# Scalar engine: exponentials ahead of the first projection copy in the relative-attention stage

**Trace summary.** The page is one execution under the profiler, slowest core; times in us unless marked ns, Lnnn a source line. Parts: engine busy times, 40 slices in busy tenths (PEclk is TensorE's granted clock), DMA queues, the critical chain, the costliest instruction groups (busy, mean ns, idle before and its releaser), DMA issues. The chain is left out here.

```text
span 3336.9 us, 48214 instructions
## 1 busy us (share of the span) xinstructions
PE 2888.5 (87%) x15152; PEld 1787.3 (54%) x15153; DVE 1673.9 (50%) x5173; ACT 1337.4 (40%) x3503; POOL 355.2 (11%) x381
## 2 busy tenths in 40 slices
PE   4979999999986899996888827799899996999978
PEld 2535555555554576763555514566677773444434
DVE  2556666666665222225777685455111114667663
ACT  1025444444443233324777602222222223656654
POOL 0000001100001000004110001122000003212101
PEclk9679999999998899997999958999899997989989
DMA  8059000000001511101000000420110111000001
GB/s 152 13 167 349 17 9 9 9 5 5 9 9 64 194 33 33 33 29 58 14 18 1 1 3 16 164 80 27 57 32 31 33 30 49 18 9 17 1 12 33
DMA packets 117597, 153.70 MB, mean 46 GB/s; under 512 B 12615, under 2 KB 102299, under 8 KB 116923
## 3 DMA queue, kind: packets, MB, share of 16 engines
q1 hardware_dynamic: 77099, 94.91, 8.7%
q10 hardware_dynamic: 31120, 34.85, 4.1%
q0 software_dynamic: 9216, 21.84, 2.1%
HBM read 80.30 MB, written 71.26 MB: 45 GB/s over the span
## 5 line engine op out<-in xcount | busy, mean ns | idle before, releaser
L2864 ACT ACTIVATE a_e<-psum_banks 128x999 f32<-128x999 f32 x256 | 252.2, 1003 | 125.7 <-PE psum_banks L2794 123.0
L838 ACT ACTIVATE a_s<-a_s,a_neg_max 128x333 f32<-128x333 f32 x384 | 216.0, 564 | 196.1 <-DVE a_neg_max L878 196.0
L2029 PE MATMUL psum_banks<-f_w_up,f2b_x_t 128*128 x784 | 243.1, 464 | 0.7 <-ACT f2b_x_t L2049 0.6
L1284 ACT ACTIVATE a_s<-a_s,a_neg_max 128x205 f32<-128x205 f32 (+2 forms) x384 | 192.9, 507 | 23.7 <-DVE a_neg_max L1323 23.7
L878 DVE CUSTOM_DVE_ANT_0 a_s<-psum_banks,a_bias 128x333 f32<-128x333 f32 x384 | 178.2, 501 | 39.1 <-PE psum_banks L751 30.2
L2908 DVE TENSOR_REDUCE a_den<-a_e 128x4 f32<-128x1332 f32 x96 | 147.0, 1536 | 93.4 <-ACT a_e L2864 93.2
L762 PE MATMUL psum_banks<-ident,a_s 128*128 128x128 f32 (+1 forms) x1152 | 165.7, 281 | 30.5 <-ACT a_p_t L830 28.0
L2073 ACT ACTIVATE f0b_hid_t<-psum_banks,f0b_b_up 128x128 f32<-128x128 f32 x392 | 106.4, 382 | 208.2 <-PE psum_banks L2017 208.2
L2029 PEld LDWEIGHTS psum_banks<-f_w_up,f2b_x_t 128*128 128x128 f32 x784 | 146.9, 192 | 75.1 <-issue 3.8
L762 PEld LDWEIGHTS psum_banks<-ident,a_s 128*128 128x128 f32 (+1 forms) x1152 | 138.4, 147 | 87.5 <-ACT a_p_t L830 45.4
L2042 PE MATMUL psum_banks<-f_w_down,f0b_hid_t 128*128 x784 | 179.3, 382 | 3.1 <-ACT f0b_hid_t L2073 2.7
(11 more groups left out here) (394 smaller groups left out, 5233.2 us busy)
## 6 DMA issues: line engine op xcount, KB each, us to landing
x_rows_dram<-h_stream SPq DMA_DIRECT2D x1, 21504.0 KB, 65.1
y_rows_dram<-h_stream SPq DMA_DIRECT2D x1, 21504.0 KB, 128.3
f_w_up<-f_wgu_dram SPq DMA_DIRECT2D x8, 1408.0 KB, 12.5
f_w_up<-f_w_dram SPq DMA_DIRECT2D x8, 1024.0 KB, 10.2
f_w_down<-f_w_dram SPq DMA_DIRECT2D x8, 1024.0 KB, 11.4
f0b_x<-x_rows_dram ACTq DMA_DIRECT2D x49, 128.0 KB, 2.0
y_rows_dram<-f0b_y ACTq DMA_DIRECT2D x49, 128.0 KB, 1.7
f2b_x<-x_rows_dram ACTq DMA_DIRECT2D x49, 128.0 KB, 2.0
```

Of the source, the lines that this page charges most:

```text
L838: last = nc.scalar.activation(part, part, ACT.Exp, bias=neg_max[:, g % 2, t, x:x + 1], scale=-1.0, accum_out=row_sum[:, g % 2, t, x:x + 1])
L1284: nc.scalar.activation(part, part, ACT.Exp, bias=neg_max[:, g % 3, t, strip:strip + 1], scale=-1.0, accum_out=row_sum[:, t, at:at + 1]).th ...
L2029: last = nc.tensor.matmul(psum[:, u, 0:HALF], x_t[:, k, :], plan.w_up[:, bass.ds(e, 1), k, u * HALF:(u + 1) * HALF].rearrange("p a f -> p ...
L2864: nc.scalar.activation(e[:, g % 2, first:first + BANKS, :], psum[:, b:b + BANKS, 0:SEQ], ACT.Exp, scale=SCALE).then_inc(scores_drained, 1)
```

**Starting point.**

| | us |
|---|---|
| kernel before, median of 3 | 3338.72 (3331.32 to 3341.32) |
| profiled execution, its own time | 3338.72 |
| span of its profile | 3336.9 |
| PE busy over the span | 2888.5 (87%) |
| DVE busy | 1673.9 (50%) |
| ACT busy | 1337.4 (40%) |

**Reference program.**

```python
q = (x @ Wq).reshape(b, n, h, d).transpose(0, 2, 1, 3)
kv = x @ Wkv
k, v = jnp.split(kv, 2, axis=-1)          # reshaped to heads like q
dots = jnp.einsum('bhid,bhjd->bhij', q, k) * scale
dots = dots + _rel_bias(rel_emb, n)[None]
attn = jax.nn.softmax(dots, axis=-1)
out = jnp.einsum('bhij,bhjd->bhid', attn, v)
return out.transpose(0, 2, 1, 3).reshape(b, n, h * d) @ Wo + bo
```

**Modification.** In ScalarE's program of the stage, the copy of a third's first beside item is moved from before the third's exponentials (and the router's small exponential) to behind them. The order on TensorE and VectorE stays.

```diff
                 for g in range(STEPS):
                     for t, items in enumerate(thirds(g)):
-                        for item in items[:1]:
-                            drain_beside(item)
                         if g < LAST:
                             exponentials(g, t)
                         n, c = divmod(g, PAIRS)
                         if 1 <= n < NS and (c, t) == (6, 0):
                             router.act_exp(act, n - 1)
+                        for item in items[:1]:
+                            drain_beside(item)
                         if 1 <= g <= LAST:
                             for j in (2 * t, 2 * t + 1):
                                 drain_transposed((g - 1, j // NT, j % NT))
```

**Forecast.** TensorE was taken to set the stage's pace, busy 757.39 of 815 us. Some 9 us lost a sequence, taken as 5 us net, times 8 sequences, gave 40 us: about 3381 us, range 3350 to 3408.

**Effect.** Slower: a run takes 1.2% more time than it did.

| | us |
|---|---|
| kernel before, median of 4 | 3338.41 |
| kernel after, median of 4 | 3378.30 (3369.03 to 3383.21) |
| ratio after / before | 1.0119, 95% interval 1.0091 to 1.0148 |
| profiled execution of after, its own time and span | 3371.02 and 3369.2 |

The change made the kernel slower by about 40 us.

A forecast was written before the change was run, and what follows sets the result against it.

The forecast's parts named there:

- TensorE paces the stage: In this stage TensorE is busy 757.39 of 815 us, so the change counts only where it moves a matmul's start.
- The price of an ordinary first third: ScalarE's q copy waits for the bias pass and two exponentials of 0.56 us; the v fill moves about 1.4 us.
- The price where VectorE is late: Bias pass ends near 620.1, so the q copy moves to about 621.3 and the next fill comes 3.1 us later.
- The gross loss: Five first thirds lose 1 to 3 us each, two or three other thirds about 1 us: some 9 us a sequence.
- the roughly 1 us allowed for such a place: Two or three thirds of a sequence other than first thirds were expected to lose about 1 us.
- The net: VectorE catching up and absorbed old waits leave 5 us a sequence, times 8 sequences, 40 us.
- The other outcome that the prediction allowed for: Exponentials start about 0.5 us earlier; a third of TensorE's 57.6 idle us returns, about 3320 us; chance faster 0.07.
- The price of a pair of exponentials: The two ScalarE exponentials now ahead of the copy were taken at 0.56 us each.

**Why the prediction was right.**

Main cause, shown: TensorE waited for the one PSUM bank through which all side work goes (projections to q, k and v, transposed inputs and the like, here called beside items), which ScalarE now frees only after two exponentials. Each step of the stage has three thirds; in five of the eight first thirds of a sequence TensorE fills q, does transposes and then fills a second item into that bank. Before, the kernel took 3338.41 us, and 3337.93 us when timed together with the kernels named here. With the copy moved in first thirds alone it took 3378.56 us, the whole loss; with it moved in all other thirds alone 3335.83 us, no loss. With the changed order kept and the second item of each first third filled into another, idle bank it took 3320.07 us. The control with that bank and the old order took 3321.51 us, so of the 58 us that the bank gains under the changed order about 42 are what the order had cost.

Point by point:

- That TensorE paces the stage, so that only its idle time counts, held. It was busy 757.39 us in the body of the stage before and 756.08 after, and its idle time there grew from 57.6 to 88.9 us; the stage, from first to last exponential, went from 821.1 to 852.7 us.
- The price of an ordinary first third was given as 1.4 us. The v fill began 0.70 us after the transposes ahead of it began before, and 2.09 us after, 1.39 us later; TensorE idled 1.27 us for the copy of q. Waiting for VectorE's bias pass is part of it: the copy of q at 715.85 follows the exponentials of 714.73 and 715.30, and those follow the bias pass of 714.18. The Trainium skill, "PSUM — Partial Sum Buffer", section "Engine vs sequencer instructions", says that ScalarE's queue is strictly first in, first out and that matmuls start in program order. By that rule neither engine can pass what it waits for, and the trace agrees: in another first third the fill of q ended near 642.9 us, yet ScalarE, idle for 2.86 us, began with the exponential of 643.92 and copied q only at 645.05.
- The price where VectorE is late was given as 3.1 us, and this was too much. At the same place the v fill moved by 2.12 us (2.83 us after the start of the transposes instead of 0.71), with 2.01 us of idle time. VectorE was less late there: the second half of its bias pass began 0.68 us after the transposes instead of 1.66. The prediction had said that stalls let VectorE catch up, but had counted it only in the total.
- The gross loss was put at some 9 us a sequence, with 1 to 3 us in each of five first thirds. One sequence of the profile after (the 108.5 us from the k fill of 636.91) holds 10.3 us of waits for ScalarE at the bank: in first thirds with two items 2.01, 0.68, 0.76, 1.27 and 2.43 us, and 0.49, 0.95, 0.33 and 1.34 us elsewhere. The 1.34 us, a k fill one third behind q, is larger than the roughly 1 us allowed for such a place. It stands behind a copy of q from a first third too, so 8.5 of the 10.3 us belong to first thirds. The other copies, moved alone, cost nothing in all: waits behind these copies grew by some 10 us over the stage, while the transposes waited 4.5 us less for ScalarE and a q fill 4.7 us less for VectorE.
- The net was put at 5 us a sequence, 40 us in all. GpSimd's addition of the output bias (L675) marks the sequences: five of them in the middle of the stage took 104.0 us each before (308.88 to 829.06) and 109.0 after (316.81 to 861.63), 4.9 us more. The prediction had taken its 5 us without working them out. The first and last sequences lost less, since the whole stage grew by 31.6 us in this profile. Some 5 us of the 10.3 stand in place of old waits. Over the stage the waits behind q copies grew from 0.5 to 54.9 us and those of fills of the transposed input behind its own copy from 0.6 to 5.4; those of the transposes for ScalarE fell from 28.0 to 14.5, those of a q fill for VectorE from 5.9 to 1.0, and those of k fills for the routed input's copy (8.6 us) went. The forecast was 3381 us, the time 3378.30. That it lies so near is in part luck, since the terms missed on both sides: 3.1 us against 2.12, roughly 1 against 1.34, eight full sequences against a stage that lost less at its ends.
- The other outcome that the prediction allowed for, in which earlier exponentials give back a third of TensorE's idle time, did not happen. By VectorE's waits the exponentials did come earlier: it waited 98.8 us for them in the stage instead of 132.1, and 104.6 instead of 130.6 with the other bank in use under both orders. But with the bank relieved in first thirds the two orders took 3320.07 and 3321.51 us, and 3321.45 and 3322.15 with it relieved in more places. Where a bank wait of 1.34 us was taken away, the wait at the transposes grew from 0.23 to 0.36 + 1.10 us. In the same stretch, with the bank relieved in more places, the old order waits 2.52 us, all at the transposes, and the changed order 2.73 us, of which 1.27 us stand behind copies of the transposed input. So in that place the shorter waits of the transposes were no gain: TensorE had waited elsewhere.

The price of a pair of exponentials was read from rows of 0.56 us each. The Trainium skill, "ScalarE: Activation LUTs", section "What ACT_TABLE_LOAD costs", gives about 280 ns plus 0.833 ns a column for an activation with a bias operand, which makes an estimate of 557 ns for 333 columns. The trace agrees, with a median of 562 ns before.

What stays open: the second bank gained 16 us under the old order too. It removed waits of 13.3 us (8.6 us of k fills for the routed input's copy, 4.7 us of k fills for the copy of v), and a new wait of 5.1 us of v fills for k copies came. From the first exponential to the end of the last TensorE's idle time fell by 10.6 us, and its busy time by 5.8 us (762.4 to 756.6) at practically the same number of matmuls. Under the changed order the other bank took 36.3 us of idle and 12.4 us of busy time away. Why the busy time fell is not shown. The waits of 11.0 us behind q that remained were not removed, so whether earlier exponentials would pay there was not tried.

**What to carry to other kernels.**

Where many fills share one buffer, the copy that frees it is urgent work for the engine that does it, even if nothing reads the copy for a long time: count the time from fill to next fill of that buffer against the time until the copy ends, place by place. An earlier start of a chain is worth something only if the pacing engine waits for that chain and for nothing else; a wait that shrinks when another grows may only have moved. Moving a copy costs little where other work of the pacing engine lies between two fills, as in the last thirds here, where the product with v runs ahead of the next fill: in the sequence counted above one fill behind it waited for a ScalarE copy, for 0.33 us.

**What the runs showed beside that.**

How unevenly the loss is spread is worth noting: the 7 of 13 moved copies that lie in first thirds carried all of it and the other 6 none (ratio 0.9991, 0.9979 to 1.0002), though waits of up to 0.95 us behind these show in the profile after. That the second bank would bring the kernel 0.5% below its time before under the changed order had not been expected. With the second bank, used in first thirds only or once more and under either order, the stage took between 804.6 and 805.0 us from first to last exponential, while the split of TensorE's waits differed.
